# Placing the work that one stage does ahead for the next anew: gates in two parts, folded weights early, sums in smaller batches

## The edit

The gate choice is cut into `gate_logits` (maximum, difference, signal to GpSimd) and `choose_experts` (all that needs the exponential). In the attention, the turn and the gate products of the next layer's first group move up within the last but one image, the logits end that image's list on VectorE, and the choice follows the head normalisation of the next. In stage 2 the turn, the gate products, the logits and the power move up within the last pair, and the choice stays where the whole was. In the expert layers, the weights of the following stage are made on GpSimd at the layer's start (three diagonal sets for stage 2; the batch norm fold for stage 3) instead of on VectorE and GpSimd in the last step; the sums for the following stage's first tokens come before the bias sums of the last step, and the tokens before its first expert sum. For stage 3, two images are normalised ahead instead of one, and the remaining 24 tiles of sums are made in batches of 8 and 16.

```diff
-def choose_experts(dve, chain, F, scores, p, logit_done, gates_read, exp_done, count):
+def gate_logits(dve, chain, F, scores, logit_done, gates_read):
 
     wide = lambda a: a.unsqueeze(2).broadcast_to([P, GT, NE])
-    smax, logit, prob, ge, rank, best = F.smax, F.logit, F.prob, F.ge, F.rank, F.gate[:, p, :, :]
+    smax, logit, rank = F.smax, F.logit, F.rank
     chain.sync(dve.tensor_reduce(smax[:, :], scores, AX.X, ALU.max))
     chain.sync(dve.tensor_tensor(logit[:, :, :], scores, wide(smax[:, :]), ALU.subtract))
     dve.sem_inc(logit_done, 1)
     dve.sem_inc(gates_read, 1)
     for e in range(NE):
         dve.memset(rank[:, :, e], float(NE - 1 - e))
+
+
+def choose_experts(dve, chain, F, p, exp_done, count):
+
+    wide = lambda a: a.unsqueeze(2).broadcast_to([P, GT, NE])
+    smax, prob, ge, rank, best = F.smax, F.prob, F.ge, F.rank, F.gate[:, p, :, :]
     wait(dve, exp_done, count)
     chain.sync(dve.tensor_reduce(smax[:, :], prob[:, :, :], AX.X, ALU.add))
...
+    def dve_logits(self, dve, chain):
+        dve.wait_ge(self.gates_in, 1)
+        gate_logits(dve, chain, self, self.gp.rearrange("p (t e) -> p t e", e=NE), self.logit_done, self.gates_read)
+
     def dve_gates(self, dve, chain):
-        dve.wait_ge(self.gates_in, 1)
-        choose_experts(dve, chain, self, self.gp.rearrange("p (t e) -> p t e", e=NE), 0, self.logit_done,
-                       self.gates_read, self.exp_done, 1)
+        choose_experts(dve, chain, self, 0, self.exp_done, 1)
...
-    def pool(self, pool):
+    def pool_weights(self, pool):
         pool.memset(self.mhalf[:, :], -0.5).then_inc(self.consts, 1)
         pool.memset(self.xp[:, :, :, :], 0.0).then_inc(self.consts, 1)
         pool.wait_ge(self.consts, 2)
+        for w in (2, 1, 0):
+            ins = self.make_diag(pool, w)
+        ins.then_inc(self.consts, 1)
+        pool.wait_ge(self.consts, 3)
+
+    def pool_rstd(self, pool):
         pool.wait_ge(self.var_done, 1)
         pool.tensor_tensor(self.rstd[:, 0:8], self.var[:, 0:8], self.mhalf[:, 0:8], ALU.pow
                            ).then_inc(self.rstd_done, 1)
-        self.make_diag(pool, 1)
-        self.make_diag(pool, 0)
...
-        self.make_diag(dve, 2)
...
+    def pool_weights(self, pool):
+        taps, bn, wq = self.T["l3_taps"], self.T["l3_bn"], self.T["l3_wq"]
+        inv, shift = self.inv, self.shift
+        TAPS = KS * KS
+        chain = Chain(pool, self.consts)
+        pool.memset(self.mhalf[:, :], -0.5)
+        chain.sync(pool.memset(self.xp[:, :, :, :], 0.0))
+        chain.sync(pool.tensor_scalar(shift[:, :], bn[:, 3, :], BN_EPS, None, ALU.add))
+        chain.sync(pool.tensor_tensor(inv[:, :], shift[:, :], self.mhalf[0:C, 0:2], ALU.pow))
+        chain.sync(pool.tensor_tensor(inv[:, :], inv[:, :], bn[:, 0, :], ALU.mult))
+        chain.sync(pool.tensor_tensor(shift[:, :], bn[:, 2, :], inv[:, :], ALU.mult))
+        pool.tensor_tensor(shift[:, :], bn[:, 1, :], shift[:, :], ALU.subtract)
+        chain.sync(pool.tensor_tensor(taps[:, :, :], taps[:, :, :], inv[:, :].unsqueeze(2).broadcast_to([C, 2, TAPS]),
+                                      ALU.mult))
+        chain.sync(pool.tensor_tensor(self.wqt[:, :, :], wq[:, :].unsqueeze(1).broadcast_to([C, TAPS, INNER]),
+                                      taps[:, 0, :].unsqueeze(2).broadcast_to([C, TAPS, INNER]), ALU.mult))
+        pool.sem_inc(self.folded, 1)
...
-        for t in range(2):
-            ins = dve.tensor_scalar(self.xn[:, 0, t, :], self.T["X"][:, t, :], self.mean[:, t:t + 1],
-                                    self.rstd[:, t:t + 1], ALU.subtract, ALU.mult)
+        for n in range(4):
+            ins = dve.tensor_scalar(self.xn[:, n // 2, n % 2, :], self.T["X"][:, n, :], self.mean[:, n:n + 1],
+                                    self.rstd[:, n:n + 1], ALU.subtract, ALU.mult)
...
+            if follow:
+                follow.pool_weights(pool)
...
-                follow.pool(pool)
+                follow.pool_rstd(pool)
...
+                if begun:
+                    begun.dve_sums(dve, ahead)
                 bias_sums(g, p, chain)
                 if not last:
                     stats_of(g + 1, chain)
                 if begun:
-                    begun.dve_sums(dve, ahead)
+                    begun.dve_tokens(dve, ahead)
                 expert_sum(g, p, 0, chain)
                 if not last:
                     apply_of(g + 1, chain)
-                if begun:
-                    begun.dve_tokens(dve, ahead)
                 expert_sum(g, p, 1, chain)
                 if not last:
                     low_of(g + 1, 1 - p)
...
                 if begun:
                     begun.dve_weights(dve, ahead)
                 expert_sum(g, p, 2, chain)
-                if begun:
-                    begun.dve_rest(dve, ahead)
...
-                    if e == NE - 1 and last and follow:
+                    if e == NE - 2 and last and follow:
                         pe.wait_ge(xt_done, STEPS - 1)
                         pe.wait_ge(gates_read, STEPS - 1)
+                        follow.pe_weights(pe)
+                    if e == NE - 1 and last and follow:
                         follow.pe_turn(pe)
-                        follow.pe_rest(pe)
...
                     norm_heads(st - 1)
+                if st == NB - 1:
+                    F.dve_gates(dve, chain)
                 if 2 <= st + 4 < NB:
...
                 if st == NB - 2:
                     F.dve_low(dve)
-                    F.dve_gates(dve, chain)
+                    F.dve_logits(dve, chain)
...
                     exps(st, 1)
+                if st == NB - 2:
+                    F.act_tokens(act)
                 if live(st + 2):
                     unit_high(st + 2, 1)
...
+                if st == NB - 2:
+                    pe.wait_ge(S["unit_done"], 3 * NB)
+                    F.pe_turn(pe)
                 if live(st):
...
-                if st == NB - 2:
-                    pe.wait_ge(S["unit_done"], 3 * NB)
-                    F.pe_turn(pe)
-                if st == NB - 1:
-                    F.pe_gates(pe)
...
                 if live(st + 2):
                     unit(st + 2, 2)
+                if st == NB - 2:
+                    F.pe_gates(pe)
                 if live(st - 1):
...
                     keys(p, i)
+                if p == NP - 1:
+                    F.pool_exp(pool)
                 for i in range(2):
                     bilinear(p, i)
-            F.pool_exp(pool)
...
+                if p == NP - 1:
+                    F.dve_low(dve)
+                    F.dve_logits(dve, chain)
...
                 if p == NP - 1:
-                    F.dve_low(dve)
                     F.dve_gates(dve, chain)
...
+                if p == NP - 1:
+                    F.pe_turn(pe)
...
+                if p == NP - 1:
+                    F.pe_gates(pe)
...
-                if p == NP - 1:
-                    pe.wait_ge(S["xp_done"], NP)
-                    F.pe_turn(pe)
...
-                if p == NP - 1:
-                    F.pe_gates(pe)
...
-    FIRST = 8
+    FIRST, SECOND = 8, 16
...
-                if st == -1:
-                    rstd_of(1, slice(FIRST, NT))
+                if st == 0:
+                    rstd_of(1, slice(FIRST, SECOND))
+                if st == 3:
+                    rstd_of(2, slice(SECOND, NT))
...
-            dve.sem_inc(S["xn_done"], 1)
+            dve.sem_inc(S["xn_done"], 2)
             for st in range(-2, NI + 2):
                 if live(st - 2):
                     output(st - 2)
-                if live(st + 3):
+                if live(st + 3) and st + 3 > 1:
                     ln_apply(st + 3)
...
-                    ln_stats(FIRST, NT)
+                if st == 0:
+                    ln_stats(FIRST, SECOND)
+                if st == 3:
+                    ln_stats(SECOND, NT)
```

More of the change, by code:

```diff
@@ L587, in dve_weights @@
     def dve_weights(self, dve, chain):
-        self.make_diag(dve, 2)
-    def dve_rest(self, dve, chain):
         pass
@@ L597, in pe_turn, with pe_weights @@
         ins.then_inc(self.turned, 1)
-    def pe_rest(self, pe):
+    def pe_weights(self, pe):
         pass
@@ L627, in begin, with pool_rstd @@
         self.T, self.tp, self.bank = T, tp, bank
[L628 to L631, removed]
-        return self
[L634 to L637, removed]
+        (self.consts, self.var_done, self.rstd_done, self.xn_done, self.turned, self.folded, self.vw_in, self.step) = (
+            s.sem(f"next_{n}") for n in ("consts", "var_done", "rstd_done", "xn_done", "turned", "folded", "vw_in",
+                                         "step"))
+        return self
+    def pool_weights(self, pool):
[15 more added lines that the diff above has]
+        pool.sem_inc(self.folded, 1)
+    def pool_rstd(self, pool):
         pool.wait_ge(self.var_done, 1)
@@ L640, in pool @@
                            ).then_inc(self.rstd_done, 1)
```

(14 more changed lines are left out.)

## The program it belongs to

```python
x = x + _L0_conv_ref(_ln_c(x), ...)                 # stage 0: 13x13 and 3x3 depthwise
t = _to_tokens(x); t = t + _L0_ffn_ref(_ln_t(t), ...); x = _from_tokens(t, x)
x = x + _L1_conv_ref(_ln_c(x), ...)                 # stage 1: attention, 6 heads
t = ...;           t = t + _L1_ffn_ref(_ln_t(t), ...)
x = x + _L2_conv_ref(_ln_c(x), ...)                 # stage 2: deformable attention
t = ...;           t = t + _L2_ffn_ref(_ln_t(t), ...)
x = x + _L3_conv_ref(_ln_c(x), ...)                 # stage 3: linear attention, folded batch norm
t = ...;           t = t + _L3_ffn_ref(_ln_t(t), ...)

def _L1_ffn_ref(x, gate_w, gate_b, w1, b1, w2, b2):  # L0 and L2 alike
    scores = jnp.einsum('bsd,de->bse', x, gate_w) + gate_b
    probs = jax.nn.softmax(scores, axis=-1)
    topk_vals, topk_idx = jax.lax.top_k(probs, TOP_K)
    mask = jnp.sum(jax.nn.one_hot(topk_idx, NUM_EXPERTS, dtype=probs.dtype), axis=-2)
    masked = probs * mask
    masked = masked / (jnp.sum(masked, axis=-1, keepdims=True) + 1e-09)
    h = jax.nn.gelu(jnp.einsum('bsd,edh->ebsh', x, w1) + b1[:, None, None, :], approximate=False)
    y = jnp.einsum('ebsh,ehd->ebsd', h, w2) + b2[:, None, None, :]
    return jnp.einsum('bse,ebsd->bsd', masked, y)
```

## Baseline

| what | before |
|---|---|
| time, median of 3 | 1327.31 us |
| profiled execution, its own time | 1329.28 us |
| its span | 1327.5 us |
| TensorE (PE) busy | 1185.2 us, 89% |
| VectorE (DVE) busy | 807.7 us, 61% |
| ScalarE (ACT) busy | 483.1 us, 36% |
| GpSimd (POOL) busy | 247.3 us, 19% |
| mean granted clock of TensorE | 0.927 |

### Profiler output for the unedited kernel

One profiled execution on the slowest core, in us unless ns is written; L12 is line 12 of the kernel. 1 busy time (PEld: TensorE's weight loads), 2 busy tenths in 40 slices (PEclk: granted clock), 3 DMA queues, 4 the chain that ended last, 5 costly groups with the idle time before them and its releaser, 6 DMA issues. The chain is left out here.

```text
span 1327.5 us, 23789 instructions
## 1 busy us (share of the span) xinstructions
PE 1185.2 (89%) x8368; PEld 1030.8 (78%) x8368; DVE 807.7 (61%) x2931; ACT 483.1 (36%) x944; POOL 247.3 (19%) x225
## 2 busy tenths in 40 slices
PE   2979999948999997999998999997999999998676
PEld 2978888947999997888897667766898887887455
DVE  6136676645566652476766576643576767776556
ACT  3524333414555552333431323231433332332542
POOL 3002212121111000112121443321212122111200
PEclk9989999967999997799997999996999998999677
DMA  3201010010000000000000000000000000000000
GB/s 132 81 22 49 15 47 0 0 48 0 2 1 2 1 2 0 1 1 0 0 1 0 1 1 2 1 1 1 1 1 0 0 1 0 1 1 0 4 10 36
DMA packets 11561, 15.67 MB, mean 12 GB/s; under 512 B 7385, under 2 KB 9007, under 8 KB 11346
## 3 DMA queue, kind: packets, MB, share of 16 engines
q1 hardware_dynamic: 10754, 12.86, 3.0%
q10 hardware_dynamic: 720, 1.66, 0.3%
HBM read 11.37 MB, written 3.15 MB: 11 GB/s over the span
## 5 line engine op out<-in xcount | busy, mean ns | idle before, releaser
L928 PEld LDWEIGHTS moe_dn<-all_w,moe_hid 128*128 128x128 f32 x2304 | 272.8, 193 | 5.5
L928 PE MATMUL moe_dn<-all_w,moe_hid 128*128 128x96 f32 x2304 | 274.3, 276 | 0.0
L863 ACT ACTIVATE moe_hid<-moe_up 128x512 f32<-128x512 f32 x288 | 169.9, 599 | 233.6 <-PE moe_up L920 221.7
L918 PE MATMUL moe_up<-front_xh,front_w1h 97*128 97x512 f32 x288 | 123.7, 430 | 1.4 <-PEq L972 0.7
L811 DVE SCALAR_TENSOR_TENSOR all_X<-moe_dn,front_gate,all_X 128x96 f32 (+1 forms) x384 | 95.2, 311 | 36.7 <-PE moe_dn L928 32.9
L920 PE MATMUL moe_up<-front_xl,front_w1h 97*128 97x512 f32 x288 | 115.4, 401 | 0.0
L919 PE MATMUL moe_up<-front_xh,front_w1l 97*128 97x512 f32 x288 | 114.9, 399 | 0.0
L1351 PE MATMUL l1c_o<-l1c_vs,l1c_pt 128*128 128x64 f32 x768 | 99.3, 286 | 7.7 <-DVE l1c_ro L1131 7.7
L1351 PEld LDWEIGHTS l1c_o<-l1c_vs,l1c_pt 128*128 128x128 f32 x768 | 96.8, 203 | 9.9 <-issue 8.0
L803 DVE SCALAR_TENSOR_TENSOR all_X<-all_b,front_gate,all_X 128x96 f32 (+1 forms) x384 | 96.7, 315 | 11.4 <-DVE all_X L811 7.7
L1097 DVE TENSOR_REDUCE l1c_nmax<-l1c_sc 128x2 f32<-128x512 f32 x96 | 61.8, 687 | 40.2 <-PE l1c_sc L1318 39.5
(11 more groups left out here) (388 smaller groups left out, 2037.6 us busy)
## 6 DMA issues: line engine op xcount, KB each, us to landing
all_w<-w SPq DMA_DIRECT2D x3, 582.0 KB
all_w<-w SPq DMA_DIRECT2D x3, 576.0 KB
all_X<-x_rows SPq DMA_DIRECT2D x2, 768.0 KB, 6.9
conv_scratch<-all_X SPq DMA_DIRECT2D x2, 768.0 KB, 3.2
all_X<-conv_scratch SPq DMA_DIRECT2D x2, 768.0 KB, 4.9
out_tokens<-l3f_y SPq DMA_DIRECT2D x5, 288.0 KB, 2.1
l0c_band<-band ACTq DMA_DIRECT2D x1, 1248.0 KB, 9.3
all_b<-b SPq DMA_DIRECT2D x3, 192.0 KB
```

The costliest lines, as they stand in the source:

```text
L863: act.activation(hid[:, n, :], up[n % UPS][:, :], ACT.Gelu).then_inc(hid_done, 1)
L918: pe.matmul(bank, w1h[:, n, :], xh[:, p, :], start=True, stop=False)
L928: last = pe.matmul(dn[e % 2][:, j * C:(j + 1) * C], hid[:, n, j * P:(j + 1) * P], w2[:, n, :], start=(k == 0), stop=(k == KC - 1))
```

## On the chip

The edit saved 1.6% of the run time.

The kernel after takes 1305.87 us (median of 4 runs, 1305.21 to 1306.59) against 1326.79 us before (4 runs, 1325.97 to 1327.48): a ratio of 0.9843 with a 95% interval of 0.9826 to 0.986. The profiled execution's span fell from 1327.5 to 1304.6 us.

A forecast was written before the change was run, and what follows sets the result against it. TensorE was taken to bound the kernel, with gains only where it idles or runs at lower clock. Terms of 17, 11.5, 4.5 and about 4 us gave 37, less 2 for extra VectorE and GpSimd work: 1292 us, range 1282 to 1306.

The forecast's parts named there:

- Attention into expert layer 1: Handover from attention to expert layer 1: split gates remove TensorE's 7.70 us wait and shorten work behind it, 17 us won.
- Stage 2 into expert layer 2: Handover from stage 2 to expert layer 2: 7.63 us idle and some 4 us of half clock, 11.5 us won.
- Expert layer 1 into stage 2: Handover from expert layer 1 to stage 2: diagonals leave the last step, turned tokens come earlier, 4.5 us won.
- Extra GpSimd work at the start of the expert layers: First expert step and last pair of stage 2: VectorE and GpSimd work now meeting them, 2 us taken off.
- Stage 3: Stage 3's start: two images normalised ahead and smaller batches of sums stop holding the taps, about 4 us won.

## Looking back

### Why the prediction was right, and where it was not

The forecast was 1292 us in a range of 1282 to 1306, so 35 us won; 20.9 came. The median of 1305.87 lies 0.13 us inside the range and two of the four executions (1306.42 and 1306.59 us) outside it: that the range held was luck. The direction was right, two of the three large terms came within 0.3 us, the largest was about 3 us too large, and one term had the wrong sign.

**The main cause of the gain is that the gate choice no longer stands between TensorE and the work that it waits for.** Before, VectorE stopped inside the choice for GpSimd's power (2.7 us), then made the choice (about 3 us), and only then normalised the head (`l1c_ro`) that TensorE was waiting for. VectorE's timeline of the kernel before:

```profile
515.05 0.17 DVE L412 TENSOR_REDUCE front_smax<-front_prob 128x4 f32<-128x16 f32 x1 [2.71 <-POOL front_prob L475]
...
518.31 0.62 DVE L1131 SCALAR_TENSOR_TENSOR l1c_ro<-l1c_o,l1c_rinv 128x192 f32<-128x192 f32 x2
```

In the kernel after, the same normalisation comes ahead of the choice:

```profile
511.71 0.62 DVE L1140 SCALAR_TENSOR_TENSOR l1c_ro<-l1c_o,l1c_rinv 128x192 f32<-128x192 f32 x2
```

With the gates whole again, the turn, gate products, copies and power at their old places, and everything else as after, the kernel took 1333.48 us, 27.6 us more than after. By the traces of the two, this run was 13.1 us behind at the first product of expert layer 1 and 22.9 us at that of expert layer 2. The last 3.2 of the 26.1 us between the two profiled executions arise behind that, in code that both share, and are not shown to be the gates'. Of the 22.9 us the two waits (7.69 and 7.62 us instead of 0.51 and 0.57) make up 14.2. Most of the rest goes with the lower clock behind them: from the attention's sixteen products to the first expert product it was 21.45 us instead of 13.97. The split alone, without the moved turn and gate products, was not tried.

**Attention into expert layer 1, forecast 17 us (the wait, 9 us of work behind it at full clock, 2 us in the first expert products, less 2 for gaps):** 14.1 us by the traces, up to the first expert product. The wait went from 7.70 to 0.51 us, as reasoned, and the sixteen products behind it came 6.6 us earlier. Mis-sized was the clock: the work from there to the first expert product became 7.5 us shorter (13.97 us instead of 21.46, of which 19.1 were work and not the forecast's 18.5) and not 9, as the clock still falls to 0.50 in the attention's tail, and the first expert products run at the lower clock until about 532 us. The 2 us that the sum counted for them did not come: from the first of them to the first down product it is 7.0 us now and was 6.6.

**Stage 2 into expert layer 2, forecast 11.5 us (the wait and some 4 us of lower clock):** 11.3 us. The wait is 0.57 us instead of 7.63, and the stretch from there to the first expert product 13.84 us instead of 16.78.

**Expert layer 1 into stage 2, forecast 4.5 us (earlier tokens, no wait for them, faster last products):** 4.8 us. The four normalised tiles took 1.05 us of VectorE instead of 3.69 beside GpSimd's diagonals, TensorE's wait of 2.04 us for them is gone, and the last 48 products took 5.50 us instead of 8.17. This part was read from the traces only and not tried by itself. VectorE's timeline before, then after:

```profile
702.75 3.69 DVE L583 TENSOR_SCALAR third_xn<-all_X,third_mean,third_rstd 128x96 f32<-128x96 f32 x4 [0.92 <-POOL third_rstd L569]
```

```profile
687.23 1.05 DVE L595 TENSOR_SCALAR third_xn<-all_X,third_mean,third_rstd 128x96 f32<-128x96 f32 x4
```

**Extra GpSimd work at the start of the expert layers, 2 us taken off:** it was met, but not by TensorE. VectorE's sixteen bias sums took 8.30 us instead of 4.13 at the start of layer 1, and TensorE was busy all through the windows behind it. What TensorE waited for VectorE's normalised tokens inside the expert layers was 4.4 us in layer 1, against 4.3 before, and 4.6 us in layer 2, against 5.2 before.

**Stage 3, forecast 4 us won: 1.8 us were won on the way to it and 7.6 lost in it, from the first to the last query convolution.** This is the step that failed: "Two images normalised ahead and smaller batches give about 4 us." It rested on the reading that one batch of 24 sums and its long power held the taps of the next image. The trace of the kernel before shows that only the sums did: the taps began 1.4 us after the power and ran beside it, so for that wait a shorter power had nothing to give.

```profile
1097.78 3.92 DVE L1990 BATCH_NORM_STATS2 fourth_stats<-all_X 128x6 f32<-128x96 f32 x24
...
1102.89 4.17 POOL L1953 TENSOR_TENSOR fourth_rstd<-fourth_var,fourth_mhalf 128x24 f32<-128x24 f32 x1 [8.55 <-DVEq L2001]
...
1104.29 4.54 DVE L2027 SCALAR_TENSOR_TENSOR l3c_ykv<-fourth_xp,all_l_taps,l3c_ykv 96x256 f32<-96x256 f32 x8
```

Nor did the argument look at what stands behind each batch in GpSimd's list. The new batches sit at images 0 and 3, and there GpSimd, which takes its list in order, waits for VectorE's sums and makes a power of 1.64 or 2.91 us before a product that needs neither; TensorE waited 2.73 and 5.54 us for that product, and its clock fell. With that product moved ahead of the power and nothing else changed, the kernel took 1299.39 us, 6.5 us less, and the stage 120.6 us between its first and last query convolution, against 127.1 after and 119.5 before. With the sums back in one batch at the start it took 1297.6 us, and the stage 120.8. None of the orders tried brought the stage under the 119.5 us of before: VectorE has to make the same sums, in small batches or in one, and moving its mask ahead of them as well gave 1301.72 us, no less than GpSimd's order alone.

**The last layer, no term in the sum:** 1.7 us lost with the same code. From that layer's first turn to the end the mean granted clock was 0.70 over 100.27 us, against 0.73 over 98.56 us before. The profiled execution with the sums back in one batch had 0.73 and 96.46 us there; those of the other three changed kernels had 0.70 and 99.9 to 101.0 us. So this stretch, whose code none of them touches, moved by up to 4.6 us together with its clock. What decides between the patterns was not found.

### What to carry to other kernels

Where one engine asks another for a slow value, cut the request from the use and put other work between them: here that was worth about 23 us, and over a third of that was not the wait itself; most of that part went with the lower clock behind it. Before moving a batch to a later place, read the lists of all engines that its value passes through: what stands behind the new wait, and is it needed sooner than the batch? And an idle engine's early work is not free for its neighbour, so place it where the neighbour has room.

### What the runs showed of the hardware that was not expected

Some GpSimd work lengthens the VectorE operations beside it. VectorE's timeline of the kernel before at the start of expert layer 1, then VectorE and GpSimd in the kernel after:

```profile
540.66 4.13 DVE L803 SCALAR_TENSOR_TENSOR all_X<-all_b,front_gate,all_X 128x96 f32<-128x96 f32 x16 [0.34 <-PEq L972]
```

```profile
526.57 8.30 DVE L812 SCALAR_TENSOR_TENSOR all_X<-all_b,front_gate,all_X 128x96 f32<-128x96 f32 x16 [0.34 <-PEq L981]
...
527.83 4.84 POOL L569 TENSOR_TENSOR third_diag<-all_ident,all_l_taps 96x864 f32<-96x864 f32 x3
```

The same sixteen sums took 4.13 us before, and the extra 4.17 us are nearly the length of the three diagonal sets, as if VectorE had stood while GpSimd ran. The Trainium skill, page "SBUF — State Buffer", section "SBUF: two separate sides", says that VectorE and GpSimd share a pair of ports under an exclusive lock, and that an operation of VectorE with two inputs in SBUF is among those that take it, against a GpSimd operation that reads SBUF; the trace agrees with that for these diagonals. It does not for GpSimd's power, which reads SBUF too: eight taps of VectorE, which have two inputs in SBUF, took 4.54 us with 2.8 us of the power beside them (stage 3 of the kernel before), against 4.30 and 4.33 us for the images before and after, so there the measurement decides.

The kernel with the sums back in one batch also showed two levels among runs of the same program: 1295.31 and 1295.47 us with a mean granted clock of 0.944, and 1299.73 and 1300.25 us with 0.939. A difference of 4 us between kernels of this kind can thus come together with the clock's pattern, without any change of the program, which is why the stage's own stretch is given above beside the total.

GpSimd's power costs by its width: 1.64 us for 8 columns, 2.91 for 16 and 4.17 for 24, or (4.17 - 1.64) / 16 = 0.16 us for each further column. Splitting a batch of 24 in 8 and 16 therefore costs only 1.64 + 2.91 - 4.17 = 0.4 us of GpSimd's time in itself, and what it costs the kernel is decided by where the parts stand.
